# Two narrow attentions: the copy of a weighed pair, the statistics and the weighing in another order

### Which function is being tuned?

```python
# x (2, 1024, 256); ctx_1024 (2, 77, 256)
...
x = x + tanh(g_xattn[2]) * _L2_xattn_ref(ctx_1024, ctx_1024, _layernorm(x), mask, L2 weights...)
x = x + tanh(g_ffn[2]) * _L2_ffn_ref(_layernorm(x), ...)
x = x + tanh(g_xattn[3]) * _L3_xattn_ref(_layernorm(x), ctx_1024, ctx_1024, L3 weights...)
x = x + tanh(g_ffn[3]) * _L3_ffn_ref(_layernorm(x), ...)

def _L2_xattn_ref(values, keys, queries, mask, Wv, Wk, Wq, Wo, bo):
    ...
    energy = einsum('nqhd,nkhd->nhqk', q, k)
    energy = where(mask == 0, -1e20, energy)
    attention = softmax(energy / sqrt(256), axis=3)
    out = einsum('nhql,nlhd->nqhd', attention, v).reshape(N, q_len, 256)
    return out @ Wo.T + bo

def _L3_xattn_ref(Q_decoder, K_encoder, V_encoder, Wq, bq, Wk, bk, Wv, bv, Wo, bo):
    ...
    scores = einsum('bhqd,bhkd->bhqk', Q, K) / sqrt(16)
    attn = softmax(scores, axis=-1)
    out = einsum('bhqk,bhkd->bhqd', attn, V).transpose(0, 2, 1, 3).reshape(b, sd, 256)
    return out @ Wo + bo
```

### What was edited?

In both attentions ScalarE copies the weighed pair in front of the exponential of tile t+2, not behind it. VectorE takes the statistics of two rows one tile later than it adds their residuals. In the fourth layer's attention only (`w_query` is given), TensorE weighs the pair in front of the scores of tile t+2, not behind them and the turning of tile t+3. No arithmetic is added or taken away.

```diff
--- before.py
+++ after.py
@@ -653,6 +653,7 @@
     def pe_attention(pe, n, wo, w_query=None, at_end=None):
         g0, pair0 = NT * n, PAIRS * (n - 5)
         lhs = xnTt if w_query is None else qTt
+        weigh_first = w_query is not None
 
         def turn_tile(t):
             pe.wait_ge(normed, g0 + t + 1)
@@ -720,11 +721,14 @@
             pe_turn_probabilities(pe, n, t)
             if t % 2 and t >= 3:
                 outputs(t // 2 - 1)
+            weighing = t % 2 == 0 and t >= 2
+            if weighing and weigh_first:
+                weigh(t // 2 - 1)
             if t + 2 < NT:
                 scores(t + 2)
             if t + 3 < NT:
                 turn_tile(t + 3)
-            if t % 2 == 0 and t >= 2:
+            if weighing and not weigh_first:
                 weigh(t // 2 - 1)
             if w_query is not None and t + 3 < NT:
                 project(t + 3)
@@ -787,10 +791,10 @@
             if t + 3 < NT:
                 keep_tile(t + 3)
             if t % 2 == 0:
+                if t >= 2:
+                    keep_outputs(t // 2 - 1)
                 if t + 2 < NT:
                     power(t + 2)
-                if t >= 2:
-                    keep_outputs(t // 2 - 1)
             if q_bias is not None and t + 3 < NT:
                 keep_query(t + 3)
         if not outputs_later:
@@ -805,6 +809,8 @@
             dve.wait_ge(outputs_made, pair0 + t // 2 + 1)
             dve.wait_ge(bo_added, NT * (n - 5) + t + 1)
             dve.scalar_tensor_tensor(x[:, t, :], output_bank(t), gate, x[:, t, :], ALU.mult, ALU.add).then_inc(added, 1)
+
+        def statistics(t):
             dve.wait_ge(added, g0 + t + 1)
             dve.bn_stats(bn6[:, t, :], x[:, t, :]).then_inc(dve_step, 1)
             vs()
@@ -830,10 +836,15 @@
                 if t % 2 and t >= 5:
                     residual(t - 5)
                     residual(t - 4)
+                if t % 2 == 0 and t >= 6:
+                    statistics(t - 6)
+                    statistics(t - 5)
 
             dve_softmax(dve, n, t, src, after_shift, False)
-        for t in range(NT - 4, NT):
-            residual(t)
+        for t in range(NT - 6, NT):
+            if t >= NT - 4:
+                residual(t)
+            statistics(t)
 
     shares_made = sem("shares_made")
```

### Where does the old version spend its time?

One profiled execution on the slowest core, in us unless ns is written; L12 is line 12 of the kernel. 1 busy time (PEld: TensorE's weight loads), 2 busy tenths in 40 slices (PEclk: granted clock), 3 DMA queues, 4 the chain that ended last, 5 costly groups with the idle time before them and its releaser, 6 DMA issues.

```text
span 3401.5 us, 39094 instructions
## 1 busy us (share of the span) xinstructions
PE 3102.4 (91%) x14866; PEld 2119.5 (62%) x14866; DVE 1855.7 (55%) x3026; ACT 1184.8 (35%) x2206; POOL 625.7 (18%) x958
## 2 busy tenths in 40 slices
PE   7989899999999999999999998769988788995996
PEld 5668677677667766776666665455655544553564
DVE  5986787568766856783211014653227666665113
ACT  4433323542363345332222212221224345552332
POOL 1306301000100010011100001220434321111453
PEclk9999999999999999999999998879989889997998
DMA  5100100010010001000100000002550011012633
GB/s 135 59 1 1 52 1 1 13 65 1 0 52 25 1 13 39 25 1 1 38 25 13 13 1 19 1 1 99 206 182 1 16 36 47 27 42 77 220 119 107
DMA packets 85391, 150.97 MB, mean 44 GB/s; under 512 B 26357, under 2 KB 62743, under 8 KB 80471
## 3 DMA queue, kind: packets, MB, share of 16 engines
q1 hardware_dynamic: 70327, 77.15, 7.4%
q0 software_dynamic: 14880, 71.33, 6.0%
HBM read 173.14 MB, written 17.56 MB: 56 GB/s over the span
## 4 chain that ended last, share of the span: by engine, by line
PE 75%; DVE 12%; DMA 4%; issue 4%; ACT 3%; POOL 1%; SPq 0%; ACTq 0%; POOLq 0%; DVEq 0%
PE psum L391 10%; PE psum L414 9%; PE psum L1615 6%; PE psum L1603 6%; PE psum L1277 6%; PE psum L1289 6%; PE psum L2094 4%; DMA L_results<-shared,prep 3%; DVE row L2924 2%; PE psum L2115 2%; PE psum L975 2%; PE psum L427 2%; PE psum L2248 2%; PE psum L684 2%; PE psum L2715 1%
## 5 line engine op out<-in xcount | busy, mean ns | idle before, releaser
L391 PE MATMUL psum<-Vt,shared 128*128 128x256 f32 (+1 forms) x1600 | 367.2, 385 | 12.9 <-ACT shared L552 12.0
L414 PE MATMUL psum<-Kt,xnTt 128*128 128x512 f32 (+1 forms) x960 | 343.9, 508 | 0.5 <-ACT xnTt L497 0.5
L391 PEld LDWEIGHTS psum<-Vt,shared 128*128 128x128 f32 (+1 forms) x1600 | 299.9, 191 | 68.7 <-issue 30.6
L414 PEld LDWEIGHTS psum<-Kt,xnTt 128*128 128x128 f32 x960 | 179.4, 189 | 158.6 <-issue 153.4
L2924 DVE TENSOR_REDUCE row<-psum 128x1 f32<-128x128 f32 (+7 forms) x256 | 187.6, 754 | 119.6 <-PE psum L2673 117.5
L1289 PEld LDWEIGHTS psum<-expert_w,prep 128*128 128x128 f32 x1024 | 194.6, 190 | 78.1 <-issue 57.9
L1289 PE MATMUL psum<-expert_w,prep 128*128 128x256 f32 x1024 | 240.8, 379 | 0.0
L1277 PE MATMUL psum<-weights,expert_w 128*128 128x512 f32 x512 | 240.3, 593 | 0.0
L2813 ACT ACTIVATE prep<-psum 128x512 f32<-128x512 f32 (+3 forms) x384 | 171.1, 490 | 141.8 <-PE psum L2695 141.3
L1177 DVE SCALAR_TENSOR_TENSOR bias<-Kt,small,bias 128x1232 f32<-128x1232 f32 x96 | 149.2, 1554 | 129.7 <-ACT Kt L1161 128.4
L588 DVE TENSOR_REDUCE row<-shared 128x16 f32<-128x1232 f32 x112 | 160.5, 1433 | 92.0 <-ACT shared L506 70.3
(11 more groups left out here) (403 smaller groups left out, 5938.1 us busy)
## 6 DMA issues: line engine op xcount, KB each, us to landing
expert_w<-in_L_xattn_Wf SPq DMA_DIRECT2D x16, 512.0 KB, 5.8
weights<-q_parts SPq DMA_DIRECT2D x32, 144.0 KB
weights<-k_parts SPq DMA_DIRECT2D x96, 48.0 KB
weights<-in_L_xattn_Wk SPq DMA_DIRECT2D x4, 1024.0 KB, 4.9
weights<-in_L_xattn_Wv SPq DMA_DIRECT2D x4, 1024.0 KB, 7.0
weights<-in_L_xattn_Wq SPq DMA_DIRECT2D x4, 1024.0 KB, 5.6
weights<-in_L_xattn_Wo SPq DMA_DIRECT2D x4, 1024.0 KB, 5.5
weights<-in_L_ffn_w SPq DMA_DIRECT2D x8, 512.0 KB, 4.6
```

The costliest lines, as they stand in the source:

```text
L391: ins = pe.matmul(o_bank(t), probT[0:rows, t % 2, c, :], Vt[0:rows, t // TB, c, :], start=(c == 0), stop=(c == CH - 1))
L414: ins = pe.matmul(flat[:, par * 3 * BANK + at:par * 3 * BANK + at + cols], xnTt[:, par, k, :], Kt[:, t // TB, k, src:src + cols], start=(k ...
```

### What were the times without the change?

| what | value |
|---|---|
| median of 3 runs | 3408.57 us (3405.18 to 3412.9) |
| profiled execution | 3403.49 us, its span 3401.5 us |
| TensorE busy | 3102.4 us, 91% of the span |
| VectorE busy | 1855.7 us, 55% |
| ScalarE busy | 1184.8 us, 35% |
| GpSimd busy | 625.7 us, 18% |
| third layer's attention, 2095 to 2275 us | TensorE busy 117.41 of 180.00 us, VectorE 116.84, granted TensorE clock 0.82 |
| fourth layer's attention, 2548 to 2700 us | TensorE busy 122.23 of 152.00 us, VectorE 106.18, granted TensorE clock 0.93 |

### What did the forecast say?

No engine is full; a loop over a pair of tiles through TensorE, VectorE, ScalarE and GpSimd sets the pace. Terms: -25 + 12 = -13 us with the clock, -6 without; likeliest -12, so 3397 us, range 3384 to 3410.

### What happened to the run time?

The kernel needs nearly the same time, 0.32% less.

The changed kernel takes 3399.07 us (median of 20 runs), the kernel before 3409.58 us in the same comparison: ratio 0.9968, 95% interval 0.9959 to 0.9977. The change makes the kernel faster by about 11 us. The profiled execution of it has a span of 3399.4 us, at a granted clock of 0.957.

A forecast was written before the change was run, and what follows sets the result against it.

The forecast's parts named there:

- Third layer, the wait of 2.4 us behind the exponential: Third layer's attention: with the copy first, the output product follows the transposes directly, 2.4 us less per pair, six pairs.
- Third layer, 0.6 us for the statistics: Third layer's attention: one statistics leaves the stretch between the residuals, another stands behind them; estimated 0.6 us off each pair.
- Third layer, the clock: Third layer's attention: if shorter idle time keeps TensorE's clock up, about 1.2 us more per pair; 25 us instead of 18.
- Fourth layer, 1.8 us per pair for the weighing: Fourth layer's attention: scores behind the weighing make VectorE wait about 2.2 us, 1.8 staying per pair; about 10 us lost.
- Fourth layer, 2 us once for the root on GpSimd: Fourth layer's attention: the later statistics hold GpSimd's next root back once, estimated 2 us lost.
- The way to the other side: Third layer's clock stays low, fourth's falls with longer TensorE waits, about 2 us more per pair there; near 3416 us.

### Why was the prediction right, term by term?

**The outcome.** The forecast was about 12 us less (3397 us), by a large gain in the third layer's attention and a smaller loss in the fourth's. Measured were 3399.07 us against 3409.58 us. The two attentions moved by -23.2 and +11.0 us from first to last scores; forecast were -25 (with the clock) and +12. The cause of the gain is the copy of the weighed pair in front of the exponential: with the copy alone moved the kernel took 3390.38 us against 3405.29 us of the kernel before beside it (0.9953). The cause of what is lost is the weighing in front of the scores: alone it makes the kernel slower, 3418.76 us (1.0039), and with the weighing put back behind the scores and the rest of the change kept the kernel takes 3385.12 us (0.9938).

**Third layer, the wait of 2.4 us behind the exponential.** It was read from one row, the idle 2.41 us in front of the output product that a ScalarE copy ended. That wait is gone and the pair fell from 20.5 to 20.9 us to 16.80 us, 3.7 to 4.1 us per pair where 3.0 without and 4.2 with the clock had been forecast. The step that made the reading possible was to look at ScalarE's program order, not its load: it was busy 46 of 156 us there, and its idle time stood in front of the copy, in an exponential that waited for VectorE.

**Third layer, 0.6 us for the statistics.** Take a pair from the scores behind one output product to those behind the next, and subtract the time of these scores, which moves with the clock (2.36 us at a granted clock of 1.00, up to 3.34 where it is lower). What is left (without the first pair) is 17.75 us before, 17.12 us with the later statistics alone, 15.07 us with the copy alone and 14.44 us with both. So the later statistics take 0.63 us off a pair with and without the copy, and the copy 2.7 us. Over the whole attention the statistics turn 135.4 us with the copy alone into 131.6 us.

**Third layer, the clock.** That the clock would come up was forecast as an "if", worth 1.2 us per pair. With copy and statistics together it came up: the first output product takes 2.42 us and the next six 1.89 us, at a granted clock of 1.00, where six products of before took 3.78 us, at 0.50. It is worth less than forecast, because with the copy in front a slow product hardly counts. With the copy alone moved, pairs whose product took 1.89, 3.41 and 3.37 us all last 15.06 to 15.08 us besides their scores. What is left can be worked out from rows: a product of 3.78 us from 2157.03 on would end at 2160.81, 0.31 us behind the start of the scores at 2160.50, and the scores themselves take 2.36 us instead of 2.75 to 3.17 us, so 0.7 to 1.1 us together. With 2.41 and 0.63 us this makes up the 3.7 to 4.1 us measured. No run held the clock down by itself, so its share stays an estimate. The Trainium skill, page "TensorE: Matmul & The Clock Gate", Part 1, lists two clock states for the load of a single core, 1.2 and 2.4 GHz, with none between. The trace agrees: the same eight matmuls take 3.78 us at the one and 1.89 us at the other, exactly twice, and the products between (3.41, 3.37, 3.01, 2.66 us) consist of matmuls from 0.38 us, the time at the full clock, to 0.63 us.

**Fourth layer, 1.8 us per pair for the weighing.** The argument was that the scores had their input just in time, and that they would stand behind a wait for a residual and a weighing of 2.3 us. Measured: TensorE waits 1.27 us, weighs 2.32 us, and VectorE waits 2.21 us for the scores (2.2 us forecast). The four pairs in the middle take 17.4 us in the mean, against 15.7 us before and 15.6 us with the scores first. Over the attention the place of the weighing costs 8.7 us (137.5 against 128.8 us), forecast were about 10.

**Fourth layer, 2 us once for the root on GpSimd.** The aggregate of eight tiles hangs on the statistics, and GpSimd waits for it in its own order, 1.58 us with the later statistics alone and 3.88 us in the changed kernel. With the statistics alone the summing of tile 13 comes 2.3 us later behind that of tile 11. This and 1.6 us at the start of the fourth layer's attention eat up what the later statistics win in the third layer: alone they give 1.0005 (0.9995 to 1.0015).

**What no term held.** That the fourth layer's 11.0 us come so near to the forecast 12 is in part luck. The first four tiles there take 33.0 us before and 34.4 us with the weighing put back, 1.4 us more for which there was no term. Each kernel with one part moved, whichever it was, shows 34.1 to 34.6 us there; why, no run shows.

**The way to the other side** was a clock that stays low in the third layer and falls in the fourth. It didn't happen: over the two attentions 0.91 and 0.94 were granted, before 0.80 and 0.94.

### What carries over to other kernels?

When an engine waits for a copy, look at what stands in front of the copy in the copying engine's own order: a short copy behind an operation that waits for a third engine inherits that wait. Moving it ahead won 20.5 us in one attention here and cost the other 1.0 us, less than the 2.5 us by which an untouched attention differed between two executions. An operation that fills a gap behind the critical one becomes a loss when it moves in front of it with a wait of its own, so ask of every moved instruction what it waits for and who stands behind it. Judge a change of several reorderings part by part: here one part gave 0.47%, one took 0.3 to 0.4%, and one gave nothing by itself.

### What did the runs show of the hardware?

With the copy alone moved, the same output product in the same loop takes 1.89 us in two pairs and 3.41, 3.37, 3.01 and 2.66 us in the next four; the granted clock over it is 1.00 in the two and 0.53, 0.56, 0.62 and 0.71 in the four. So a loop whose order of work doesn't change need not stay at one clock level. With the statistics a tile later as well, which brings the waiting in front of the weighing from 0.89 to 0.44 us, the products from the second on take 1.89 us (the last, behind a wait, 1.99). An idle stretch of TensorE can cost twice, once as a wait and once as slower work behind it: with the later statistics alone it stood 3.43 us for GpSimd once, and the ten transposes behind that took 2.40 us at a granted clock of 0.50, where before they took 1.31 us behind 1.92 us, at 1.00.
